# GpSimd's damage differences of an attention block: each lag as one run of 1024 - 8g elements in place of two rows of 512

## The chip, the cores and the metric

The kernel runs on one core of a Trainium2 chip. The metric is the device time of one execution in microseconds (us). Engines are named as in the profile: PE is TensorE's matmul, PEld its weight load, DVE is VectorE, ACT is ScalarE, POOL is GpSimd, SP is SyncE.

## The reference, cut to what matters

One transformer block on x of 16 batches x 512 positions x 128 channels: a windowed attention with 16 heads, then a gated MLP, each followed by a residual and a layer norm. The attention has no query-key product. For each head and each of 64 lags it takes the difference of two projected rows, sends it through two small GELU networks ("bond" and "damage"), and makes the logit of that lag from both:

```python
strain = disp_win - disp[:, :, :, None, :]            # 64 lags, 16 heads, 16 numbers each
bond_act   = gelu(strain @ W_strain + rel_emb @ W_pos)
damage_act = gelu(strain @ W_dmg + b_dmg)
logits = bond_act @ W_bond - 10.0 * sigmoid(damage_act @ W_dmg_out + b_dmg_out)
weights = softmax(where(cmask, logits, -inf))
x = layernorm(x + (weights @ val_win) @ W_cproj)
x = layernorm(x + mlp(x))       # silu gate, two 512x512 gelu layers, ternary weights
```

The multiplication by `W_dmg` is done once on the rows; what is left for each lag is a subtraction of two shifted copies, a GELU and a small matmul.

## The kernel before, in words

The 16 batches are 16 iterations. Each has 32 chunks of work for each kind (damage and bond); chunk c belongs to lag group g = c // 4 (0 to 7) and v = c % 4, and holds two lags, 8g + v and 8g + v + 4. A lag is 128 partitions (8 heads x 16 numbers) x two halves f of the heads x T = 512 positions. Lags of group g are useful in only 512 - 8g positions of each half.

For a damage chunk, GpSimd subtracts (`differences`, L491 to L506) into one of four slots of the ring `zp`; ScalarE applies GELU in place (`gelu`, L821); TensorE contracts the slot into the PSUM bank `LD` (`contract`, L946), and frees it by `g_used`. For a bond chunk the same goes through VectorE (L595), the ring `zv`, ScalarE L821 and the bank `LB`. ScalarE alternates damage and bond chunks, so it does 64 GELUs an iteration, and in between a tanh for each group (L826), the exponential (L836), and the MLP's functions (L840, L844, L850) of earlier batches. The MLP, the values and the output of batch b are done in iterations b + 1 to b + 3, in hand-written places between the chunks (tables `PE_MLP`, `ACT_AT`, `DVE_AT`, `POOL_AT`); every engine runs its own list in order, with semaphore waits. GpSimd has, besides the differences, two small steps for the layer norms in an iteration (`inverse_deviation`, L511 and L513).

GpSimd waits, before chunk c, until TensorE has used chunk c - 4, and before chunk 0 of an iteration until VectorE has written `dsub` for it (`copy_d`, L573). What it subtracts from or by is `dsub`, or for v = 0 and g > 0 the copy `dshift`, which lies two elements further on and is made by a DMA (L417) in each iteration. Chunk 0 of an iteration has only one lag (1024 elements); the other is constant.

Before the change every other chunk writes all 2 x 2 x 512 = 2048 elements of its slot. ScalarE and TensorE read w = T - 8g of each row of 512 (`slot_rows`, `chunk_parts`):

```python
def slot_rows(ring, n, size, c):
    _, _, w, first = chunk_parts(c)
    return ring[:, n % size, T * 2 * first:].rearrange("p (s t) -> p s t", t=T)[:, :, 0:w]
```

Of the kernel before, what the change touches and what calls it, by code (L numbers as in the profile page):

```python
# [26 lines left out]
P = 128  # L27
# [13 lines left out]
BOND, DMG = 0, 1  # L41
# [12 lines left out]
ZV_RING, ZP_RING = 4, 4  # L54
# [76 lines left out]
def block_kernel(nc, xT, x, W_dispT, W_val, relT, W_strain, W_pos, W_bond, W_dmg, b_dmg, W_dmg_out, b_dmg_out,  # L131
                 W_cproj, w1T, w1_s, w2T, w2_s, h1T, h1_s, h2T, h2_s, w3T, w3_s, out):
    B, T, C = x.shape
# [11 lines left out]
    with ctx:  # L145
        def sb(name, shape):
            return ctx.enter_context(nc.sbuf_tensor(name, shape, F32))
# [9 lines left out]
        zp = sb("zp", [P, ZP_RING, 2048])  # L157
# [5 lines left out]
        dsub = [sb(f"dsub{i}", [P, 2, T]) for i in range(2)]  # L163
        dshift = sb("dshift", [P, 2 + 2 * T])
# [103 lines left out]
        def iterations(body):  # L268

            for it in range(B + LAST_STAGE + 1):  # L270
                body(it, it % 2)

        def exists(it, stage):

            return 0 <= it - stage < B

        def at(p, it, v):

            return v % STEP == p and exists(it, v // STEP)
# [5 lines left out]
        def wait(eng, s, value):  # L285

            if value > 0:
                eng.wait_ge(s, value)

        def chunk_parts(c):  # L290
            g, v = c // 4, c % 4
            return g, v, T - 8 * g, (1 if c == 0 else 0)
# [4 lines left out]
        def pair_at(buf, kind, lag, dims):  # L297

            full = pair[buf][:, 2 * T * kind:]
            return bass.AP(pair[buf], full.offset + lag, [list(full.ap[0])] + dims)  # L300
# [145 lines left out]
        @block.gpsimd  # L446
        def _(pool):
            step = [0]

            def link(ins):  # L450
                step[0] += 1
                ins.then_inc(pool_const, 1)
                pool.wait_ge(pool_const, step[0])


            link(pool.memset(ident[:, :], 0.0))
            link(pool.affine_select(out=ident[:, :], in_=ident[:, :], compare_op=ALU.not_equal, fill=1.0, base=0,
                                    pattern=[[-1, P]], channel_multiplier=1))
            link(pool.memset(rep, 0.0))
            link(pool.affine_select(out=rep.rearrange("d (h o) -> d h o", h=HH), in_=rep.rearrange("d (h o) -> d h o", h=HH),  # L460
                                    compare_op=ALU.not_equal, fill=1.0, base=0, pattern=[[0, HH], [-1, BD]],
                                    channel_multiplier=1))
            link(pool.memset(perm[:, :], 0.0))
            pv = perm[:, :].rearrange("p (f h l) -> p f h l", f=2, l=8)
            link(pool.affine_select(out=pv, in_=pv, compare_op=ALU.not_equal, fill=1.0, base=0,
                                    pattern=[[-64, 2], [-1, 8], [-8, 8]], channel_multiplier=1))
            link(pool.memset(selm[:, :, :, :], 0.0))
            for v in range(4):
                sv = selm[:, :, v, 8 * v:8 * v + 8]
                link(pool.affine_select(out=sv, in_=sv, compare_op=ALU.not_equal, fill=1.0, base=0,  # L470
                                        pattern=[[-8, 2], [-1, 8]], channel_multiplier=1))

            link(pool.memset(m8[:, :], 1.0))
            link(pool.affine_select(out=m8[:, :], in_=m8[:, :], compare_op=ALU.is_ge, fill=0.0, base=0,
                                    pattern=[[-BD, HH]], channel_multiplier=1))
            link(pool.affine_select(out=m8[:, :], in_=m8[:, :], compare_op=ALU.is_ge, fill=0.0, base=BD - 1,
                                    pattern=[[BD, HH]], channel_multiplier=-1))

            link(pool.memset(gmax[:, 0:8], MASKED))
            link(pool.memset(gmax[:, 8 + T:], 0.0))  # L480
            link(pool.memset(mhalf[:, :], -0.5))
            link(pool.memset(epst[:, :], LN_EPS))
            assert step[0] == POOL_CONSTS

            pool.memset(xTv[:, :], 0.0).then_inc(later_zero, 1)
            pool.memset(vpad[:, :, :, :, :], 0.0).then_inc(later_zero, 1)

            def body(it, par):
                def differences(c):
                    g, v, w, first = chunk_parts(c)  # L490
                    if c == 0:  # L491
                        pool.wait_ge(d_copied, 2 * it + 2)
                        pool.wait_ge(dsub_ready, 2 * it + 2)
                    wait(pool, g_used, NACT * (it if c >= ZP_RING else it - 1) +
                         ACT_INDEX[(DMG, (c - ZP_RING) % NCH)] + 1)
                    n = 2 - first
                    later = pair_at(par, DMG, 8 * g + v + 4 * first, [[4, n], [T, 2], [1, T]])
                    if v == 0 and g > 0:
                        pool.wait_ge(dshift_in, 16 * (it + 1))
                        near = dshift[:, 2:2 + 2 * T].rearrange("p (f t) -> p f t", f=2)  # L500
                    else:
                        near = dsub[par][:, :, :]
                    now = near.unsqueeze(1).to_broadcast([P, n, 2, T])
                    o = zp[:, c % ZP_RING, 2 * T * first:].rearrange("p (i f t) -> p i f t", f=2, t=T)
                    first_in, second_in = (later, now) if v == 3 else (now, later)
                    pool.tensor_tensor(o, first_in, second_in, ALU.subtract).then_inc(zp_ready, 1)  # L506

                def inverse_deviation(b, var, stats, shifted_var, step_done, result, done):

                    pool.wait_ge(var, 4 * (b + 1))  # L510
                    pool.tensor_tensor(shifted_var[:, :], stats[:, :, 1], epst[:, :], ALU.add).then_inc(step_done, 1)  # L511
                    pool.wait_ge(step_done, b + 1)
                    pool.tensor_tensor(result[:, :], shifted_var[:, :], mhalf[:, :], ALU.pow).then_inc(done, 1)  # L513

                for k in range(NSLOT):
                    if exists(it, 0):
                        differences(k)
                    if at(2 * k, it, POOL_AT["rstd1"]) or at(2 * k + 1, it, POOL_AT["rstd1"]):
                        inverse_deviation(it - POOL_AT["rstd1"] // STEP, var_ready, mv, ve, rs_step, rstd, rstd_ready)
                    if at(2 * k, it, POOL_AT["rstd2"]) or at(2 * k + 1, it, POOL_AT["rstd2"]):  # L520
                        inverse_deviation(it - POOL_AT["rstd2"] // STEP, var2_ready, mv2, ve2, rs2_step, rstd2, rstd2_ready)

            iterations(body)
# [638 lines left out]
```

## Time and profile before

| | us |
|---|---|
| median of 3 runs | 2186.66 (2185.32 to 2187.46) |
| the profiled execution | 2185.52 |
| its span | 2183.8 |
| PE, ACT, POOL, DVE busy in it | 2040.6, 2012.7, 1954.9, 1828.7 |

The profiled execution lies 1.14 us below the median. Its span runs from the first instruction to the last; 1.7 us lie around it. Positions such as "at 140.85" are us from the span's start. An instruction on one engine may start some 0.1 us before the one ahead of it is written as ended, so busy times add up to slightly more than the time that they take.

### The profile page before, as it was taken

How to read it: one execution, taken by the hardware profiler on the slowest of the kernel's cores; microseconds unless marked ns; L12 is line 12 of the kernel's file. 1: busy time of each engine (PE TensorE's matmuls, PEld its weight loads, DVE VectorE, ACT ScalarE, POOL GpSimd, SP SyncE). 2: the span in 40 equal slices, each digit the busy share in tenths (PEclk: the TensorE clock that was granted, in tenths of full speed). 3: DMA queues.
4: the chain of work that ended last, by engine and by line, in shares of the span. 5: the costliest groups of instructions: out<-in, count | busy, mean ns of one | idle time of the engine just before them, and what ended most of it. 6: DMA issues, size and time to landing. Idle time of an engine off the chain costs nothing.

```text
span 2183.8 us, 47206 instructions
## 1 busy us (share of the span) xinstructions
PE 2040.6 (93%) x20438; PEld 846.7 (39%) x20438; DVE 1828.7 (84%) x2349; ACT 2012.7 (92%) x1428; POOL 1954.9 (90%) x600
## 2 busy tenths in 40 slices
PE   5667779999999999999999999999999999999887
PEld 1112224343434434343444434344443434344453
DVE  6787888988989898998989899898989989898521
ACT  5999999999999999999999999999999999999311
POOL 7999999999999999999999999999999999999000
PEclk9998999999999999999999999999999999999999
DMA  5001514252331515243241514225151522415250
GB/s 184 1 25 30 112 26 93 50 93 64 57 85 35 95 43 105 52 72 70 44 89 40 107 49 83 69 36 110 25 99 50 90 67 52 86 30 99 58 98 10
DMA packets 561359, 146.32 MB, mean 67 GB/s; under 512 B 531072, under 2 KB 548608, under 8 KB 560640
## 3 DMA queue, kind: packets, MB, share of 16 engines
q1 hardware_dynamic: 561152, 143.30, 32.4%
q8 instruction: 162, 2.65, 0.5%
q14 instruction: 45, 0.37, 0.1%
HBM read 88.15 MB, written 46.73 MB: 62 GB/s over the span
## 4 chain that ended last, share of the span: by engine, by line
PE 50%; ACT 33%; POOL 6%; DVE 5%; issue 4%; DMA 1%; SPq 0%; POOLq 0%; DVEq 0%
ACT zv L821 15%; ACT zp L821 14%; PE W L1049 12%; PE LB L946 12%; PE LD L946 10%; POOL zp L506 5%; PE W L1013 4%; PE W L1061 3%; PE W L1036 3%; PE W L989 2%; PE PD L989 2%; ACT hid L850 2%; DVE zv L595 2%; PE PD L903 1%; PE PA L903 1%
## 5 line engine op out<-in xcount | busy, mean ns | idle before, releaser
L595 DVE SCALAR_TENSOR_TENSOR zv<-pair,relR,PA 128x992 f32<-128x992 f32 (+7 forms) x1008 | 1186.8, 1213 | 25.2 <-PE LB L946 23.5
L506 POOL TENSOR_TENSOR zp<-dsub,pair 128x2048 f32<-128x2048 f32 (+1 forms) x272 | 1009.9, 3737 | 31.4 <-PE LD L946 18.2
L821 ACT ACTIVATE zp<-zp 128x1856 f32<-128x1856 f32 (+8 forms) x512 | 916.1, 1789 | 17.6 <-POOL zp L506 16.5
L821 ACT ACTIVATE zv<-zv 128x1856 f32<-128x1856 f32 (+8 forms) x512 | 915.1, 1787 | 0.0
L946 PE MATMUL LD<-zp,ctr 128*32 128x496 f32 (+7 forms) x4032 | 522.7, 582 | 43.1 <-ACT th L826 21.6
L946 PE MATMUL LB<-zv,ctr 128*32 128x496 f32 (+7 forms) x4032 | 522.1, 581 | 23.6 <-ACT zv L821 22.6
L506 POOL TENSOR_TENSOR zp<-pair,dsub 128x2048 f32<-128x2048 f32 x128 | 489.3, 3823 | 6.5 <-PE LD L946 6.3
L506 POOL TENSOR_TENSOR zp<-dshift,pair 128x2048 f32<-128x2048 f32 x112 | 428.0, 3821 | 29.2 <-PE LD L946 28.0
L1049 PE MATMUL W<-hid,h1t 128*128 128x512 f32 x512 | 247.9, 614 | 1.2 <-ACT hid L850 0.7
L1049 PE MATMUL W<-hid,h2t 128*128 128x512 f32 x512 | 240.8, 606 | 0.0
L946 PEld LDWEIGHTS LD<-zp,ctr 128*32 128x32 f32 x4032 | 112.2, 110 | 298.3 <-issue 181.9
L946 PEld LDWEIGHTS LB<-zv,ctr 128*32 128x32 f32 x4032 | 99.7, 109 | 268.9 <-issue 151.5
L628 DVE SCALAR_TENSOR_TENSOR logit<-th,LB 128x512 f32<-128x512 f32 x128 | 87.7, 685 | 106.1 <-PE LB L946 71.6
L850 ACT ACTIVATE hid<-W 128x512 f32<-128x512 f32 x128 | 74.9, 585 | 78.8 <-PE W L1049 77.9
L1049 PEld LDWEIGHTS W<-hid,h2t 128*128 128x128 f32 x512 | 91.5, 189 | 144.0 <-issue 133.1
L1049 PEld LDWEIGHTS W<-hid,h1t 128*128 128x128 f32 x512 | 88.5, 189 | 149.4 <-issue 146.1
L511 POOL TENSOR_TENSOR ve<-mv,epst 128x4 f32<-128x4 f32 x32 | 6.5, 202 | 152.8 <-DVE mv L689 152.8
L1013 PEld LDWEIGHTS W<-band,vpad 128*32 128x32 f32 x4096 | 71.2, 110 | 73.1 <-issue 66.6
L826 ACT ACTIVATE th<-LD,bcol 128x512 f32<-128x512 f32 (+7 forms) x128 | 84.0, 656 | 6.7 <-PE LD L946 6.7
L1013 PE MATMUL W<-band,vpad 128*32 128x64 f32 x4096 | 81.6, 220 | 5.8 <-DMA band<-band_scratch 5.8
L989 PE MATMUL W<-perm,logit 128*128 128x128 f32 x512 | 72.2, 285 | 15.5 <-ACT logit L836 11.8
L661 DVE TENSOR_TENSOR logit<-logit,PD 128x512 f32<-128x512 f32 (+7 forms) x128 | 77.9, 651 | 9.8 <-PE PD L978 9.3
(114 smaller groups left out, 1785.7 us busy)
## 6 DMA issues: line engine op xcount, KB each, us to landing
band<-band_scratch SPq DMA_DIRECT2D x128, 512.0 KB, 4.6
band_scratch<-ev SPq DMA_DIRECT2D x128, 256.0 KB, 3.7
dshift<-dsub SPq DMA_DIRECT2D x16, 512.0 KB, 4.4
band_scratch<-logit SPq DMA_DIRECT2D x4, 1152.0 KB, 13.1
shift_buf<-gmax SPq DMA_DIRECT2D x32, 130.0 KB, 2.4
xTp<-in_xT SPq DMA_DIRECT2D x16, 256.0 KB, 4.6
xTv<-shift_buf SPq DMA_DIRECT2D x16, 256.0 KB, 3.3
xTv<-in_xT SPq DMA_DIRECT2D x16, 256.0 KB, 2.6
```

Of the source, the lines that this page charges most:

```text
L506: pool.tensor_tensor(o, first_in, second_in, ALU.subtract).then_inc(zp_ready, 1)
L595: ins = dve.scalar_tensor_tensor(out=z[:, i, :, 0:w], in0=pair_at(par, BOND, lag, [[T, 2], [1, w]]), scalar=relR[:, 63 - lag:64 - lag], in ...
L628: dve.scalar_tensor_tensor(out=logit[buf][:, T * g:T * g + T], in0=th[:, :], scalar=-5.0, in1=LB[:, :], op0=ALU.mult, op1=ALU.add).then_in ...
L661: ins = dve.tensor_tensor(lv[:, g, 0:w], lv[:, g, 0:w], W[BANK["maxB"]][:, 8 * g:], ALU.subtract)
L821: act.activation(z, z, ACT.Gelu, bias=0.0, scale=sign).then_inc(g_ready, 1)
L826: act.activation(th[:, 0:T - 8 * g], LD[:, 0:T - 8 * g], ACT.Tanh, bias=bcol[:, 0:1], scale=0.5).then_inc(tanh_done, 1)
L850: act.activation(dst[:, ob, :], W[BANK[name]][:, :], ACT.Gelu, bias=0.0).then_inc(w_free[BANK[name]], 1)
L946: mm = pe.matmul(bank[32 * q:32 * q + 32, 0:w], ctr[:, kind, v, :], src, start=(c % 4 == 0), stop=(c % 4 == 3))
L989: mm = pe.matmul(w[:, P * g:P * g + P], logit[buf][:, c0:c0 + P], perm[:, :], start=True, stop=True)
L1013: mm = pe.matmul(w[32 * q:32 * q + 32, t], lhs, band[:, k % 2, 4 * q + h, :], start=(h == 0), stop=(h == 3))
L1036: done(name, pe.matmul(w[:, :], wt[:, P * hb:P * hb + P], yT[:, :], start=True, stop=True))
L1049: mm = pe.matmul(w[:, :], wt[:, kb, P * ob:P * ob + P], src[:, kb, :], start=(kb == 0), stop=(kb == KB - 1))
```

## The change

For each of the two lags of a chunk, GpSimd takes the two halves (512 + 512, adjacent in `pair`, in `dsub` or `dshift`, and in the slot) as one run, and ends it at 1024 - 8g, which is where the useful part of the second half ends. The end of the first half is still written. What is no longer written (8g elements of each lag) is what no engine reads.

```diff
                     n = 2 - first
-                    later = pair_at(par, DMG, 8 * g + v + 4 * first, [[4, n], [T, 2], [1, T]])
+                    run = 2 * T - 8 * g
+                    later = pair_at(par, DMG, 8 * g + v + 4 * first, [[4, n], [1, run]])
                     if v == 0 and g > 0:
                         pool.wait_ge(dshift_in, 16 * (it + 1))
-                        near = dshift[:, 2:2 + 2 * T].rearrange("p (f t) -> p f t", f=2)
+                        near = dshift[:, 2:2 + run]
                     else:
-                        near = dsub[par][:, :, :]
-                    now = near.unsqueeze(1).to_broadcast([P, n, 2, T])
-                    o = zp[:, c % ZP_RING, 2 * T * first:].rearrange("p (i f t) -> p i f t", f=2, t=T)
+                        near = dsub[par][:, :, :].rearrange("p f t -> p (f t)")[:, 0:run]
+                    now = near.unsqueeze(1).to_broadcast([P, n, run])
+                    o = zp[:, c % ZP_RING, 2 * T * first:].rearrange("p (i x) -> p i x", x=2 * T)[:, :, 0:run]
                     first_in, second_in = (later, now) if v == 3 else (now, later)
                     pool.tensor_tensor(o, first_in, second_in, ALU.subtract).then_inc(zp_ready, 1)
```

No instruction moves on any engine, and none is added or removed. On POOL, the chunks from the second group of an iteration on have another shape. These are POOL's rows of chunks 0 to 8 of an iteration before the change (`zp` is the ring, `pair` the projected rows):

```order
L506 TENSOR_TENSOR zp<-dsub,pair 128x1024
L506 TENSOR_TENSOR zp<-dsub,pair 128x2048 x2
L506 TENSOR_TENSOR zp<-pair,dsub 128x2048
L506 TENSOR_TENSOR zp<-dshift,pair 128x2048
L506 TENSOR_TENSOR zp<-dsub,pair 128x2048 x2
L506 TENSOR_TENSOR zp<-pair,dsub 128x2048
L506 TENSOR_TENSOR zp<-dshift,pair 128x2048
```

The same nine chunks after it; a line was added above, so L506 became L507:

```order
L507 TENSOR_TENSOR zp<-dsub,pair 128x1024
L507 TENSOR_TENSOR zp<-dsub,pair 128x2048 x2
L507 TENSOR_TENSOR zp<-pair,dsub 128x2048
L507 TENSOR_TENSOR zp<-dshift,pair 128x2x1016
L507 TENSOR_TENSOR zp<-dsub,pair 128x2x1016 x2
L507 TENSOR_TENSOR zp<-pair,dsub 128x2x1016
L507 TENSOR_TENSOR zp<-dshift,pair 128x2x1008
```

Chunks 0 to 3 are the same instruction as before. From chunk 4 on the output is two runs in place of one of 2048, and each run is shorter by 8 elements a group, down to 968.

## Rows read from the trace of the kernel before

**Rows 1.** The page's first part: busy us of each engine, share, instructions.
```profile
PE 2040.6 (93%) x20438; PEld 846.7 (39%) x20438; DVE 1828.7 (84%) x2349; ACT 2012.7 (92%) x1428; POOL 1954.9 (90%) x600
```

**Rows 2.** Stretches: length; PE, PEld, DVE, ACT, POOL busy; granted clock; DMA.
```profile
15.00:140.00 125.00, 81.32 (x507) 15.78 (x507) 90.07 (x86) 109.80 (x69) 118.37 (x32) 0.89 0.16 62
140.00:261.00 121.00, 87.86 (x960) 30.47 (x959) 99.58 (x107) 119.10 (x77) 119.24 (x33) 0.94 0.33 64
...
1140.00:1266.00 126.00, 125.20 (x1278) 52.64 (x1277) 113.39 (x146) 125.57 (x90) 122.07 (x37) 1.00 0.34 68
```

**Rows 3.** Waits of ACT from 0 to 420 us: total, times, longest.
```profile
ACT zp L821 <- POOL zp L506: 16.5, 16, 9.3
...
ACT th L826 <- PE LD L946: 3.0, 4, 1.0
ACT hid L840 <- PE W L1028: 1.1, 1, 1.1
```

**Rows 4.** Waits of ACT, and below of POOL, from 400 to 2000 us.
```profile
ACT th L826 <- PE LD L946: 3.6, 12, 0.3
...
POOL zp L506 <- PE LD L946: 47.8, 38, 2.1
```

**Rows 5.** POOL by shape: busy us, mean ns; idle before.
```profile
L506 POOL TENSOR_TENSOR zp<-dsub,pair 128x2048 f32<-128x2048 f32 x256 | 972.6, 3822 | 19.3 <-PE LD L946 18.2
...
L506 POOL TENSOR_TENSOR zp<-dsub,pair 128x1024 f32<-128x1024 f32 x16 | 38.1, 2382 | 12.1 <-DVE dsub L573 12.0
...
L511 POOL TENSOR_TENSOR ve<-mv,epst 128x4 f32<-128x4 f32 x32 | 6.5, 202 | 152.8 <-DVE mv L689 152.8
```

**Rows 6.** POOL in order of time, iterations 0 and 1: start, us, [idle before].
```profile
35.31 3.82 POOL L506 TENSOR_TENSOR zp<-dshift,pair 128x2048 f32<-128x2048 f32 x1 [1.21 <-PE LB L946]
39.08 3.82 POOL L506 TENSOR_TENSOR zp<-dsub,pair 128x2048 f32<-128x2048 f32 x1
...
140.85 9.95 POOL L506 TENSOR_TENSOR zp<-dsub,pair 128x1024 f32<-128x1024 f32 x3
...
197.40 3.81 POOL L506 TENSOR_TENSOR zp<-pair,dsub 128x2048 f32<-128x2048 f32 x1 [1.34 <-PE LD L946]
...
209.21 3.81 POOL L506 TENSOR_TENSOR zp<-dsub,pair 128x2048 f32<-128x2048 f32 x1 [0.30 <-PE LD L946]
...
262.01 9.98 POOL L506 TENSOR_TENSOR zp<-dsub,pair 128x1024 f32<-128x1024 f32 x3
```

**Rows 7.** The DMA that fills `dshift`: its issues, and its time to landing.
```profile
L417 SPq DMA_DIRECT2D dshift<-dsub x16: 475/500/1281, 21.5 to 1900.9; - x16
...
DMA to landing us min/median/max: 3.5/4.4/13.7
```

**Rows 8.** ACT in order of time: end of iteration 0, then iteration 1 into 2.
```profile
140.95 1.72 ACT L821 ACTIVATE zp<-zp 128x1824 f32<-128x1824 f32 x1 [0.43 <-POOL zp L506]
...
260.23 1.73 ACT L821 ACTIVATE zv<-zv 128x1824 f32<-128x1824 f32 x1
262.11 1.73 ACT L821 ACTIVATE zp<-zp 128x1824 f32<-128x1824 f32 x1 [0.15 <-POOL zp L506]
...
268.25 1.91 ACT L821 ACTIVATE zp<-zp 128x2048 f32<-128x2048 f32 x1 [0.38 <-POOL zp L506]
...
279.57 1.89 ACT L821 ACTIVATE zp<-zp 128x2016 f32<-128x2016 f32 x1
```

**Rows 9.** ACT in order of time at the same place of iteration 9.
```profile
1152.65 1.90 ACT L821 ACTIVATE zp<-zp 128x2048 f32<-128x2048 f32 x1
1154.45 1.90 ACT L821 ACTIVATE zv<-zv 128x2048 f32<-128x2048 f32 x1
1156.25 1.90 ACT L821 ACTIVATE zp<-zp 128x2048 f32<-128x2048 f32 x1
```

**Rows 10.** DVE writes the second half of `dsub` for iterations 1 and 2.
```profile
136.83 0.75 DVE L573 TENSOR_SCALAR dsub<-PD,cols 128x512 f32<-128x512 f32 x1
...
258.82 0.75 DVE L573 TENSOR_SCALAR dsub<-PD,cols 128x512 f32<-128x512 f32 x1
```

## The prediction

> **What bounds the kernel now.** I began with the busy times of the page: four engines lie between 84% and 93% of the span, and POOL is third [rows 1]. Such a list names no bound, so I cut the span by iterations [rows 2]. The reader is to compare ACT and POOL there. In iteration 9, one of thirteen that look alike, ACT is busy for 125.57 of 126.00 us, PE for 125.20 and POOL for 122.07. In the first stretch ACT has 109.80 of 125.00 and POOL 118.37; in the second, before the MLP's work has started, they are level (119.10 and 119.24 of 121.00).
>
> The waits say which of the two holds the other up, by stretch. From 400 to 2000 us, ACT waits for POOL not once; its only wait is 3.6 us for PE, in 12 parts. POOL waits 47.8 us for PE to free a slot of the ring [rows 4]. So in steady state ACT sets the pace, PE close behind, and POOL has its work ready early. The 16.5 us that ACT waits for POOL all lie before 420 us [rows 3]; 9.3 of them are the very first chunk, which comes when the setup lets it.
>
> So only the first iterations can change, and there I read the two engines in order of time. In iteration 0 POOL runs without a gap from chunk 5 (39.08) to chunk 0 of the next iteration (140.85) [rows 6]: no wait is noted between, so it alone sets the pace. ACT waits 0.43 us for the last chunk, at 140.95 [rows 8]. In iteration 1 the exponential stops ACT, POOL fills the ring and waits (1.34 at 197.40, 0.30 at 209.21), and ACT then catches up with it just at the end: 0.15 us at 262.11, 0.38 at 268.25 [rows 6, 8].
>
> **The change, part by part.**
>
> *What is removed.* Groups 1 to 7 have 4 chunks each. A chunk has two lags and loses 2 x 8g = 16g of its 2048 elements, so an iteration loses 4 x 16 x (1 + ... + 7) = 1792 elements. Group 0, and with it the short chunk 0, is unchanged.
>
> *The price of an element.* The trace has no POOL subtraction of between 1024 and 2048 elements, so I bound it. An instruction of 2048 takes 3822 ns, and one of 4 elements on the same engine 202 ns [rows 5]: the line through both is 3620 / 2044 = 1.77 ns an element. Without any fixed part it is 3822 / 2048 = 1.87 ns, the upper bound. Through the 1024-element chunk it is (3822 - 2382) / 1024 = 1.41 ns, the lower one; but that line would leave 940 ns fixed, where a whole 4-element instruction takes 202. So I take 1.77: 16g elements are 28.3g ns, from 28 ns in group 1 to 198 in group 7, and an iteration is 1792 x 1.77 = 3.17 us shorter on POOL (bounds 2.52 and 3.34). The GPSIMD Engine Reference of the Trainium skill (Elementwise, side-by-side cycle accounting) has about 2.6 cycles an element at 1.2 GHz and 4497 ns for 2048 elements. Row 3822 is 15% below that; by the page's price the estimate would be 1792 x 2.17 = 3.88 us, and the whole gain 5.1. The measured row decides.
>
> *The new shape.* The output becomes two runs instead of one of 2048; both inputs were already two runs, since the second lag starts 4 elements further on and reads the same `dsub` again. The trace has no POOL instruction with a split output. From above, the nearest row for a worse price is the 1024-element chunk: (2382 - 202) / 1020 = 2.14 ns an element. From below it is 0, as the split inputs of the 2048 row cost nothing that can be told from its rate. I take 0 and make the other end a rival.
>
> *Iteration 0.* All 28 shortened chunks lie in the gapless run, so POOL ends iteration 0 earlier by 3.17 us. ACT follows whole: in group 7 its wait of 0.43 us a chunk (0.53 with the 0.1 us by which neighbours usually overlap) is more than the 0.20 that the chunk loses, so POOL stays the slower one. Chunk 4 starts at 35.31 as before: the DMA into `dshift` is issued at 21.5 and took at most 13.7 us, which is 35.2 [rows 7], and the wait noted as one for PE was for it. At the end POOL needs `dsub`, there at 136.83 + 0.75 = 137.58, while chunk 0 began at 140.85 [rows 6, 10]: 3.27 us of cover, and VectorE itself moves forward with ACT, whose tanh it waits for. **Term A: 3.17 us.**
>
> *Iteration 1.* ACT is its own bound from about 160 to 262 us, so this adds nothing; it starts and runs 3.17 us earlier. POOL is held by the ring at chunk 18 (209.21), and from there gains 2 x 0.113 + 4 x (0.142 + 0.170 + 0.198) = 2.27 us more before iteration 2.
>
> *Into iteration 2.* That lead removes the waits with which ACT now comes out of iteration 1. At 262.11 these are 0.15 + 0.10 of lost overlap = 0.25; at 268.25 they are 0.38 + 0.10 = 0.48; and from there to 279.57 ACT follows POOL at 11.32 us for three chunks, where in iteration 9 it takes 3.60 for one [rows 8, 9]: 11.32 - 10.80 = 0.52. The cover is enough: POOL's chunk 0 would start at 262.01 - 3.17 - 2.27 = 256.57, `dsub` is there at 258.82 + 0.75 - 3.17 = 256.40, chunk 1 is done by 262.7, and ACT wants it at 268.25 - 3.17 - 0.25 - 0.48 = 264.35. **Term B: 1.25 us.**
>
> *Iterations 2 to 15, and the end.* ACT bound, PE close; a POOL that is faster by 3.17 us an iteration only waits longer for the ring: 13 x 3.17 = 41 us go there. The 1-us layer-norm steps between its chunks keep their place. After the last chunk POOL has no such work. **Term C: 0.**
>
> *Sum.* 3.17 + 1.25 = 4.4 us. The profiled execution of 2185.52 would become 2181.1; from the median, which is 1.14 higher, 2186.66 - 4.4 = **2182.3 us**, or 0.20% less. 0.2%, about what a measurement of this kernel can tell from no change, is 4.37 us. The forecast lies on that line, so the two sides share its chance.
>
> **The rivals.**
>
> 1. *The gain is lost.* POOL's time might follow something other than the elements written, or PE's lulls in the first iterations, where the granted clock is 0.89 and 0.94 rather than 1.00 [rows 2], might lengthen by what POOL gives. For it: ACT's waits for PE in iterations 0 to 2 are 3.0 and 1.1 us [rows 3], as large as the whole gain. Against it: 1024 elements do take less than 2048. Gain 0 to 2 us, 2184.7 to 2186.7.
>
> 2. *The lulls shrink with it.* The same 4.1 us could fall away if PE is fed sooner. Up to 8.5 us gained, down to 2178.2. Against it: the exponential that makes the largest of these lulls stays.
>
> 3. *Slower: the split output costs.* If the 28 instructions ran at 2.14 ns an element, one of 1984 (their mean) would take 0.20 + 4.25 = 4.45 us instead of 3.82, or 0.63 more; 17.6 us an iteration. POOL's busy 122.07 would become 139.7, above ACT's 125.6, and set the pace: 13 x 14 + 2 x 17.6 = 217 us, about 2404. It decides from far below that. In iterations 0 and 1 POOL has no reserve, so 0.09 us more on each of 28 instructions already costs 2.5 us in each, together 0.2%; from (125.6 - 122.1) / 28 = 0.13 us on it is the bound everywhere. For it: the only other shape on record has a rate 21% worse. Against it: that shape has no split output, but one run everywhere, and starts 4 elements off, as no other chunk does.
>
> 4. *POOL sets the pace throughout.* 16 x 3.17 = 51 us, 2136. Against it: not one wait for POOL between 400 and 2000 us.
>
> **How the numbers follow.** Forecast 0.70, with a range of its own of 2181.3 to 2183.8 (price bounds, plus half a microsecond either way for PE's lulls). Half of it is beyond 0.2%. Rival 1: 0.15. Rival 2: 0.05. Rival 3: 0.08. Rival 4: 0.02. Faster by over 0.2%: 0.35 + 0.05 + 0.02 = 0.42; within 0.2%: 0.35 + 0.15 = 0.50; slower: 0.08. The range that leaves out rival 3 and rival 4, and takes in most of rival 2 and all of rival 1, is 2178.5 to 2187.3.
>
> **What would show it.** On POOL's rows: 3.79 us in group 1, 3.62 in group 7, 3.82 in group 0. Its busy time falls by 16 x 3.17 = 51 us, to 1904, and its wait for PE's slots grows by about 41. Chunk 0 of iteration 1 starts at 137.7 instead of 140.85, of iteration 2 near 256.6 instead of 262.01. ACT's waits for POOL in the first 420 us fall, and those after 262 are gone; the steady period stays. The prediction is wrong if the shapes of 1016 to 968 don't lie on one line with 2048, if ACT waits for POOL after 300 us, or if the 4.4 us are there at 300 us and gone at the end.

## The result, and the profile after

| | before | after |
|---|---|---|
| median of 8 runs each | 2186.43 us (2184.59 to 2187.46) | 2180.71 us (2179.84 to 2182.87) |
| ratio to before | | 0.9975, 95% interval 0.9967 to 0.9983 |
| the profiled execution's span | 2183.8 us | 2179.6 us |

The change makes the kernel 0.25% faster, 5.7 us between the medians; the interval of the ratio (0.17% to 0.33%) has the line of 0.2% inside it, so on which side of that line the change lies stays open. The spans of the two profiled executions differ by only 4.2 us, so single executions stray by more than a microsecond, and the steps have to be read at places inside the trace.

The page's busy times after the change, to be held against [rows 1]: POOL has 1905.6 us in place of 1954.9; PE, DVE and ACT are the same to about 1 us, PE's weight loads (PEld) have 3 us more.

```profile
PE 2040.2 (94%) x20438; PEld 849.8 (39%) x20438; DVE 1828.5 (84%) x2349; ACT 2011.6 (92%) x1428; POOL 1905.6 (87%) x600
```

POOL's instructions by shape, as in [rows 5]; one line for each of five lengths (at each length all v are alike to about 0.01 us):

```profile
L507 POOL TENSOR_TENSOR zp<-dsub,pair 128x2048 f32<-128x2048 f32 x32 | 121.5, 3820 | 0.0
L507 POOL TENSOR_TENSOR zp<-dsub,pair 128x2032 f32<-128x2032 f32 x32 | 120.6, 3790 | 0.0
...
L507 POOL TENSOR_TENSOR zp<-dsub,pair 128x1984 f32<-128x1984 f32 x32 | 118.3, 3699 | 27.7 <-PE LD L947 27.7
...
L507 POOL TENSOR_TENSOR zp<-dsub,pair 128x1936 f32<-128x1936 f32 x32 | 115.1, 3620 | 0.0
...
L507 POOL TENSOR_TENSOR zp<-dsub,pair 128x1024 f32<-128x1024 f32 x16 | 37.9, 2371 | 38.1 <-DVE dsub L574 38.1
```

The lengths lie on one line: 200 ns for 112 elements, 1.79 ns each. The two runs of the output cost nothing on top.

POOL in order of time, as in [rows 6]: chunk 4 of iteration 0, chunk 0 of iterations 1 and 2, and of iteration 9:

```profile
35.04 3.79 POOL L507 TENSOR_TENSOR zp<-dshift,pair 128x2032 f32<-128x2032 f32 x1 [0.98 <-DMA dshift<-dsub]
...
137.50 6.19 POOL L507 TENSOR_TENSOR zp<-dsub,pair 128x1024 f32<-128x1024 f32 x2
...
257.04 6.15 POOL L507 TENSOR_TENSOR zp<-dsub,pair 128x1024 f32<-128x1024 f32 x2
...
1135.09 6.14 POOL L507 TENSOR_TENSOR zp<-dsub,pair 128x1024 f32<-128x1024 f32 x2 [2.00 <-DVE dsub L574]
```

From chunk 4 to the next chunk 0 POOL takes 102.46 us, where it took 105.54: 3.08 less. ACT at the places of [rows 8], and the first chunk of iterations 3 and 15:

```profile
137.60 1.73 ACT L822 ACTIVATE zp<-zp 128x1824 f32<-128x1824 f32 x1 [0.24 <-POOL zp L507]
...
258.36 1.72 ACT L822 ACTIVATE zp<-zp 128x1824 f32<-128x1824 f32 x1
...
264.01 1.91 ACT L822 ACTIVATE zp<-zp 128x2048 f32<-128x2048 f32 x1
...
274.81 1.89 ACT L822 ACTIVATE zp<-zp 128x2016 f32<-128x2016 f32 x1
...
386.54 1.05 ACT L822 ACTIVATE zp<-zp 128x1024 f32<-128x1024 f32 x1
...
1895.03 1.05 ACT L822 ACTIVATE zp<-zp 128x1024 f32<-128x1024 f32 x1
```

The first four lines are earlier than [rows 8] by 3.35, 3.75, 4.24 and 4.76 us, and the waits for POOL that stood at 262.11 and 268.25 are gone. The last two stood at 391.69 and 1900.24 before:

```profile
391.69 1.04 ACT L821 ACTIVATE zp<-zp 128x1024 f32<-128x1024 f32 x1
...
1900.24 1.05 ACT L821 ACTIVATE zp<-zp 128x1024 f32<-128x1024 f32 x1
```

They are 5.15 and 5.21 us earlier. So in this pair of executions the whole gain is there at the start of iteration 3, and twelve more iterations, with POOL shorter by 3 us in each, add 0.06 us together. ACT's waits up to 420 us, and POOL's from 400 to 2000, to be held against [rows 3, 4]:

```profile
ACT zp L822 <- POOL zp L507: 13.3, 9, 9.3
...
ACT th L827 <- PE LD L947: 2.5, 4, 0.9
ACT hid L841 <- PE W L1029: 0.8, 1, 0.8
...
POOL zp L507 <- PE LD L947: 61.5, 52, 2.2
POOL zp L507 <- DVE dsub L574: 24.3, 12, 2.4
```

In steady state POOL's spare time shows up as two kinds of wait: 13.7 us more for the ring, and 24.3 us, 2 us an iteration, for `dsub` before chunk 0.

### The profile page after: what moved, and what is told of

Same layout as the page of the kernel before. It is cut to its first block, busy times and chain, and to the rows that moved or that the text cites. A ratio compares the mean times of both kernels' runs of the same rounds, so it can differ in the third digit from the quotient of the medians.

```text
span 2179.6 us, 47206 instructions
## 1 busy us (share of the span) xinstructions
PE 2040.2 (94%) x20438; PEld 849.8 (39%) x20438; DVE 1828.5 (84%) x2349; ACT 2011.6 (92%) x1428; POOL 1905.6 (87%) x600
## 4 chain that ended last, share of the span: by engine, by line
PE 50%; ACT 34%; POOL 5%; DVE 5%; issue 4%; DMA 2%; SPq 0%; POOLq 0%; DVEq 0%
ACT zv L822 16%; ACT zp L822 14%; PE W L1050 12%; PE LB L947 11%; PE LD L947 10%; POOL zp L507 5%; PE W L1014 4%; PE W L1062 3%; PE W L1037 3%; PE W L990 2%; PE PD L990 2%; ACT hid L851 2%; DVE zv L596 1%; PE PD L904 1%; PE PA L904 1%
## 5 line engine op out<-in xcount | busy, mean ns | idle before, releaser
L507 POOL TENSOR_TENSOR zp<-dsub,pair 128x2016 f32<-128x2016 f32 (+8 forms) x272 | 984.5, 3638 | 67.0 <-DVE dsub L574 38.1
L507 POOL TENSOR_TENSOR zp<-pair,dsub 128x2048 f32<-128x2048 f32 (+7 forms) x128 | 475.8, 3717 | 12.3 <-PE LD L947 12.3
L507 POOL TENSOR_TENSOR zp<-dshift,pair 128x2032 f32<-128x2032 f32 (+6 forms) x112 | 414.8, 3703 | 29.6 <-PE LD L947 28.6
L990 PE MATMUL W<-perm,logit 128*128 128x128 f32 x512 | 72.3, 286 | 16.9 <-ACT logit L837 11.5
## 6 DMA issues: line engine op xcount, KB each, us to landing
band_scratch<-logit SPq DMA_DIRECT2D x4, 1152.0 KB, 13.1
```

The lines of the kernel that those rows point to most:

```text
L990: mm = pe.matmul(w[:, P * g:P * g + P], logit[buf][:, c0:c0 + P], perm[:, :], start=True, stop=True)
```

## The experiments

**Where the gain is made.** The shortening was confined to the first two iterations, and then to all the others. The first edit (the second has `it >= 2`):

```diff
-                    run = 2 * T - 8 * g
+                    run = 2 * T - 8 * g if it <= 1 else 2 * T
```

> The runs are shortened in iterations 0 and 1 alone; iterations 2 to 15 subtract 2048 elements as before. Theory (POOL has no reserve in the first two iterations and ACT sets the pace later): the whole gain stays, 5 to 6 us less than before, as much as the whole change gave (5.7 between the medians), and chunk 0 of iteration 3 on ACT starts near 386.5 as with the whole change. Rival (POOL sets the pace in every iteration): two sixteenths of the gain, under 1 us. Rival (the gain is that of the lulls of PE or of the tail): chunk 0 of iteration 1 would not be early.

> The other part: shortened from iteration 2 on, iterations 0 and 1 as before. Theory: nothing, within 1 us of before, although POOL is busy for 14 x 3.2 = 45 us less. ACT's chunk 0 of iterations 1 and 2 starts at 144.2 and 265.4 as before; POOL's waits grow by about the 45 us. Rival (POOL sets the pace throughout): most of the 5.7 us are here.

Iterations 0 and 1 alone: 2181.35 us against 2185.86 of the kernel before beside it, ratio 0.9981 (0.9972 to 0.9990). All others alone: 2186.58, ratio 1.0002 (0.9993 to 1.0011). ACT's first chunk of iteration 3 in the first, and then in the second:

```profile
385.74 1.04 ACT L822 ACTIVATE zp<-zp 128x1024 f32<-128x1024 f32 x1
```

```profile
391.80 1.04 ACT L822 ACTIVATE zp<-zp 128x1024 f32<-128x1024 f32 x1
```

Two iterations make 4.5 us, a little under the 5 to 6 expected, and the interval of their ratio overlaps that of the whole change; the fourteen others make no gain that shows. The early 385.74 is in part a chunk 4 of iteration 0 that could start at 34.03, where the change had 35.04 (see the last section). The waits of POOL in the second, from 400 to 2000 us, are those of the full change:

```profile
POOL zp L507 <- PE LD L947: 61.5, 52, 2.2
POOL zp L507 <- DVE dsub L574: 24.2, 12, 2.3
```

So POOL does not set the pace throughout.

**The split output by itself.** A single run, with 8 elements left out from group 1 on:

```diff
-                    run = 2 * T - 8 * g
+                    run = 2 * T - (4 if g > 0 else 0)
```

> From group 1 on each lag is a run of 1020, so the output is split in two as in the change, but only 8 elements of 2048 are left out. Theory (a split output costs nothing): 3.81 us an instruction (3.82 less 8 x 1.79 ns), the time of before within its spread. Rival (part of the gain is that a split is cheaper, or part of it is eaten by the split): an instruction off 3.81 by more than 0.02 us.

POOL by shape in this kernel, the split shape and the one run of 2048:

```profile
L507 POOL TENSOR_TENSOR zp<-dsub,pair 128x2040 f32<-128x2040 f32 x224 | 847.1, 3800 | 20.9 <-PE LD L947 19.2
...
L507 POOL TENSOR_TENSOR zp<-dsub,pair 128x2048 f32<-128x2048 f32 x32 | 121.5, 3820 | 0.0
```

3800 ns is within 0.01 us of the line's 3806: a split is free. The time of this one run, 2185.74 us, is that of before. Still its chunk 0 of iteration 1 came on ACT at 142.53, where it stood at 144.20 before, and only 0.4 us of that can be the elements; the other 1.3 is the start of chunk 4, at 34.01 instead of 35.31, to which the last section comes back.

**What made the 1024-element chunk dear.** The v = 0 chunks were taken from `dsub` in place of its displaced copy, in the changed kernel:

```diff
-                        near = dshift[:, 2:2 + run]
+                        near = dsub[par][:, :, :].rearrange("p f t -> p (f t)")[:, 0:run]
```

> The changed kernel, but the chunks with v = 0 subtract from dsub itself, not from the copy that lies two elements further on; the copy is still made and waited for, so nothing else differs. Asked: which property of the 1024-element chunk makes its rate 2.14 ns an element, on which the prediction's rival of a costly shape rested. If it is the place (its two inputs start a multiple of 4 elements apart), the seven v = 0 chunks of an iteration go to 2.14 ns an element, 4.5 us instead of 3.7, and POOL's iteration grows by 7 x 0.75 = 5 us: in iterations 0 and 1 that is 5 us and something less more, later it stays within POOL's reserve, so the kernel is 4 to 8 us slower than with the change, about the time of before. If it is the single run, the v = 0 chunks stay at 3.6 to 3.8 us and the time is that of the change.

POOL in order of time at the start of iteration 3: chunk 3, chunks 4 to 6 in one line, chunk 7:

```profile
399.21 3.82 POOL L507 TENSOR_TENSOR zp<-pair,dsub 128x2048 f32<-128x2048 f32 x1
402.98 12.08 POOL L507 TENSOR_TENSOR zp<-dsub,pair 128x2032 f32<-128x2032 f32 x3
414.98 3.83 POOL L507 TENSOR_TENSOR zp<-pair,dsub 128x2032 f32<-128x2032 f32 x1
```

Three chunks take 12.00 us from start to start; two of them are the usual 3.74, so the v = 0 chunk takes 4.52. It is the place, not the single run. The kernel came to 2191.36 us, ratio 1.0023 (1.0013 to 1.0032) to before, and 10.6 above the 2180.81 of the kernel with late memsets that ran beside it (below) and has the time of the change; expected were 4 to 8. Against the trace of the change, ACT's first chunk is 4.79 us later in iteration 1, 6.45 in iteration 2 and 8.50 in iteration 3 (395.04 instead of 386.54), so more was lost after iteration 0 than expected. Nothing is added after iteration 3, though POOL is busy for 124.07 of 126 us in iteration 9; the spans of the two profiled executions differ by 8.8 us, and the rest of the 10.6 lies between the medians and these executions.

**POOL's reserve**, the time that it idles in an iteration of the steady state. A memset behind each difference, from iteration 2 on, and then in iterations 0 and 1 alone:

```diff
                     pool.tensor_tensor(o, first_in, second_in, ALU.subtract).then_inc(zp_ready, 1)
+                    if it >= 2:
+                        pool.memset(spare[:, c % 8, :], 0.0)
```

> The changed kernel with one memset of 128x8 (0.10 us on POOL) behind each difference, from iteration 2 on; its result is read by nothing. Theory (POOL has a reserve there of some 6.7 us an iteration, 0.2 us a chunk): the time of the change, 5 to 6 us under before. Rival (POOL is on the path in steady state): 14 x 3.2 = 45 us more.

> The same memset, in iterations 0 and 1 alone: 32 x 0.10 = 3.2 us more on POOL in each. Theory (no reserve there): iteration 0 gets longer by about 3, and the lead into iteration 2 goes as well, so 4 to 5 us of the change's 5.7 are lost and the time is within 1.5 us of before. Rival (the gain came from elsewhere): the time of the change.

Late: 2180.81 us, ratio 0.9974 (0.9966 to 0.9983), the time of the change. First: 2184.25, ratio 0.9986 (0.9977 to 0.9995), 3.4 more than late and 2.2 less than before. The direction is as expected, the size was not, and the rows say why (the kernel with memsets in iterations 0 and 1, at the end of iteration 0):

```profile
135.93 3.64 POOL L508 TENSOR_TENSOR zp<-pair,dsub 128x1936 f32<-128x1936 f32 x1
139.48 0.13 POOL L510 MEMSET spare<- 128x8 f32 x1
139.54 2.42 POOL L508 TENSOR_TENSOR zp<-dsub,pair 128x1024 f32<-128x1024 f32 x1
```

With a memset of 0.13 us between them, two differences start 3.61 us apart, where it was 3.57 without: it costs 0.04, as the records of neighbours on POOL overlap. Some 1.2 us an iteration were added, not 3.2, and the late kernel was therefore a weak test of the reserve.

**A stronger test.** A longer memset, of 128x256, was to use up the reserve from iteration 2 on, but SBUF had no room for it, so it has no time. In its place, the kernel before with the dear v = 0 chunks from iteration 2 on:

```diff
-                        near = dshift[:, 2:2 + 2 * T].rearrange("p (f t) -> p f t", f=2)
+                        near = (dshift[:, 2:2 + 2 * T].rearrange("p (f t) -> p f t", f=2) if it <= 1 else
+                                dsub[par][:, :, :])
```

> The kernel before (2048 elements throughout), but from iteration 2 on the v = 0 chunks subtract from dsub itself, which the run before this one showed to cost 2.17 ns an element instead of 1.77: 7 x 0.8 = 5.6 us more on POOL in an iteration. POOL was busy there for 122.1 of 125.7 us, so its reserve is 3.6. Theory (POOL becomes the bound when the reserve is used up): the period goes from 125.7 to between 127 and 128, and 13 iterations make 17 to 30 us more than before. The changed kernel with the same dear chunks kept its period, POOL at 124.1 of 125.7. Rival (POOL's idle time is no reserve, the ring's waits are part of a cycle that any slower POOL lengthens): the changed kernel would have shown it; here it would be over 60 us.

2207.84 us, ratio 1.0097 (1.0083 to 1.0111): 21 us more. Its waits of ACT from 400 to 2000 us, and the stretch of iteration 9 as in [rows 2]:

```profile
ACT zp L822 <- POOL zp L507: 16.0, 37, 0.7
ACT th L827 <- PE LD L947: 2.4, 12, 0.2
```

```profile
1140.00:1266.00 126.00, 124.08 (x1269) 51.37 (x1268) 112.34 (x145) 124.48 (x90) 125.84 (x37) 1.00 0.34 68
```

Now POOL is the full one and notes no wait between 400 and 2000 us, ACT waits for it, and the first chunk of ACT moves from 392.56 in iteration 3 to 1918.03 in iteration 15, a period of 127.12 instead of 125.71. So POOL's idle time in steady state is a reserve that can be spent to its end. The same dear chunks in the changed kernel left the period at 125.71.

**A version that beats both.** Each of the four rows cut to what is read, in place of two runs:

```diff
-                    later = pair_at(par, DMG, 8 * g + v + 4 * first, [[4, n], [T, 2], [1, T]])
+                    later = pair_at(par, DMG, 8 * g + v + 4 * first, [[4, n], [T, 2], [1, w]])
...
-                    now = near.unsqueeze(1).to_broadcast([P, n, 2, T])
+                    now = near.unsqueeze(1).to_broadcast([P, n, 2, w])
```

> Each of the four rows of a chunk is cut to the 512 - 8g elements that are read, so a chunk loses 32g elements and not 16g, in four runs instead of two. If only elements cost (1.79 ns each by the changed kernel's rows: 200 ns for 112), group 7 takes 3.42 us and an iteration is 6.4 us shorter on POOL; ACT then sets the pace in iteration 0 too. What ACT loses to POOL after the first groups of iteration 0 adds up to about 7 us in the kernel before, so 7 to 7.5 us less than before, 1.5 to 2 less than the change. If a run's start costs, the instruction takes longer than that line says: with 0.1 us for each of two more runs, nothing is left over the change in groups 1 to 7.

> The four rows cut to 512 - 8g once more, beside the changed kernel on the same chip. Theory: 2 to 3 us less than the change (ACT's first chunk of iteration 3 starts at 384.0 in one, 386.5 in the other), 7 to 8 less than before. Rival: the two are alike, and the first run's lead of 1.7 us was chance.

> The changed kernel itself, to stand beside the one with four cut rows: 5 to 6 us less than before.

The first time 2179.00 us, ratio 0.9968 (0.9956 to 0.9981). The second time 2176.86, ratio 0.9961 (0.9948 to 0.9975), with the change beside it at 2182.55, 0.9980 (0.9971 to 0.9990). Both times it is the faster one, by 1.7 us (against the change's median of an earlier session) and 5.7 us (beside it). The intervals of the ratios still touch, but beside each other no run of one reaches those of the other (2176.20 to 2179.87, 2180.15 to 2183.76). In the traces ACT's first chunk of iteration 3 is 2.5 and 2.4 us earlier than with the change (384.02 and 383.46, against 386.54 and 385.84), as expected; what makes the medians differ by 5.7 is not shown. POOL by shape, the last group:

```profile
L506 POOL TENSOR_TENSOR zp<-dsub,pair 128x1824 f32<-128x1824 f32 x32 | 108.9, 3426 | 0.0
```

Four runs of 456 elements lie on the same line (3820 - 224 x 1.79 = 3419 ns): a row's start costs under 0.01 us. What is left of ACT's waits for POOL up to 420 us, in the second of these runs, is 13.1 us in 4 parts: 9.3 before the very first chunk, 3.55 before two more of the first chunks of iteration 0, and 0.23 in iteration 1:

```profile
ACT zp L821 <- POOL zp L506: 13.1, 4, 9.3
```

## Why the prediction was right, and where it was not

The forecast was 2182.3 us, the median is 2180.71; 5.7 us were gained where 4.4 were forecast. The median lies 0.6 us below the forecast's own range (2181.3 to 2183.8) and inside the whole one. Beyond the bounds of the price that range allowed half a microsecond for PE's lulls, and measurements stray by more: in a later session the change lay 4.2 us under the kernel before beside it (2182.55 and 2186.74). So the 1.3 us over the forecast is not established as an effect of the change.

*The price of an element* was 1.77 ns, measured 1.79; 3.79 us in group 1 and 3.62 in group 7 came as written. The Trainium skill's GPSIMD Engine Reference (Elementwise, side-by-side cycle accounting) has 4497 ns for 2048 elements. The trace has 3820 ns; only the dear chunks are near the page's figure. In the kernel that has them from iteration 2 on, 354 instructions have a mean of 4039 ns; 256 of them are cheap ones of 3822 ns, which leaves 4.6 us for each of the 98 dear ones:

```profile
L507 POOL TENSOR_TENSOR zp<-dsub,pair 128x2048 f32<-128x2048 f32 x354 | 1417.4, 4039 | 1.4 <-PE LD L947 1.4
```

*Term A*: 3.17 us forecast, 3.08 measured on POOL between chunk 4 and chunk 0. ACT came 3.35 earlier, the other 0.27 being a chunk 4 that could start sooner (35.04 instead of 35.31), which is not the change's doing. The two experiments on iterations show the place.

*Term B*: 1.25 us forecast; between the starts of ACT's chunk 0 of iteration 1 and chunk 4 of iteration 2 the lead (by how much ACT is earlier than before the change) grew from 3.35 to 4.76, so 1.41. The three waits that it was made of are gone in the trace.

*Term C* was 0. The thirteen iterations of the steady state did give nothing, and the forecast of why was half wrong. About 41 us of POOL's time were to go into waiting for the ring. In fact 13.7 did, and 24.3 went into a wait for `dsub`. The step that failed is that a faster POOL only waits longer for the ring: it left out `dsub`, whose cover of 3.27 us was read in iteration 0, and a POOL that is ahead in steady state comes 2 us before `dsub`. It cost nothing, as ACT takes chunk 0 of iteration 9 at 1140.77 and POOL began it at 1135.09.

*Iteration 2* was part of this term, and there 0.39 us more came in, between 274.81 and 386.54. ACT's wait behind PE at the first MLP step shrank there from 1.05 to 0.81; its waits for the tanh's matmul did not shrink in iteration 2 (the fall from 3.0 to 2.5 in all is one wait of iteration 0, 1.01 to 0.43). This points the way of the second rival, in small, but it is not shown to be the change: in the second trace of the changed kernel the wait at the MLP step is 0.21 and the lead at iteration 3 is 5.85, so two executions of one kernel differ by more than the 0.39 us.

```profile
385.84 1.06 ACT L822 ACTIVATE zp<-zp 128x1024 f32<-128x1024 f32 x1
```

*The end*: at the last exponential the lead of the profiled pair had shrunk from 5.21 to 4.22 us (2055.02 to 2050.80), and the span shows that. The medians have 5.7. The lead falls to 3.14 at ACT's last wait for a batch's row maxima and then partly comes back. That wait before, with the change, and in the second trace of the change:

```profile
2042.22 0.59 ACT L831 ACTIVATE gmax<-PD 16x512 f32<-16x512 f32 x1 [9.58 <-PE PD L969]
```

```profile
2039.08 0.59 ACT L832 ACTIVATE gmax<-PD 16x512 f32<-16x512 f32 x1 [11.66 <-PE PD L970]
```

```profile
2036.69 0.59 ACT L832 ACTIVATE gmax<-PD 16x512 f32<-16x512 f32 x1 [9.79 <-PE PD L970]
```

With the shorter wait the second trace keeps a lead of 5.53 at the last exponential (2049.49). Of the twelve traces six have 9.6 to 9.8 us there and six 11.4 to 11.7; the kernel shortened from iteration 2 on, as slow as before, has 11.5. So the loss at the end is not the change's; why the wait has two lengths is open.

*The rival of a costly shape* fell on both counts: split outputs are free, and the dear 1024-element chunk is so by its place. Its threshold of 3.6 us an iteration was only bracketed. Seven dear chunks cost some 5.5 us an iteration (7 x 0.78): in the kernel before that is more than POOL's reserve of 3.6, and every iteration became longer; in the changed kernel it is less than the reserve of 6.7 (125.7 less the 119.0 that POOL is busy), and the period stayed.

## What to carry to other kernels

Before pricing a shorter instruction, find the stretches in which its engine works without a gap or another engine waits for it: here they lie in two iterations of sixteen, and these alone paid. Elsewhere the saved time is reserve, which shows as waits of that engine, and not always for the partner that one expects. An engine's share of the span (90% for POOL) tells neither; the gapless run and the first wait behind it do.

## What the runs showed of the hardware

A POOL subtraction of two SBUF rows costs 1.77 to 1.79 ns an element when its second input starts 1 or 2 elements further (counted modulo 4) than its first, which is what the displaced copy and the swapped inputs of v = 3 bring about, and 4.52 us instead of 3.74 (from start to start) for 2032 elements when they start a multiple of 4 apart. Only these places were run. Number and length of the runs did not matter, down to four runs of 456 elements.

The DMA into `dshift` in iteration 0 lands at an absolute time that differs between executions: chunk 4 started at 34.01, without a wait, in the kernel with the split alone, at 35.04 with the change and at 35.59 in the kernel shortened from iteration 2 on. POOL has no reserve there, so these 1.6 us reach the later iterations and belong to any comparison of two single traces. Whether they reach the measured time is not shown: the kernel with the split alone led by 1.67 us at chunk 0 of iteration 1 and by 1.21 at the last exponential (2053.81), but its span of 2184.0 us is no shorter than that of before.

```profile
34.01 3.81 POOL L507 TENSOR_TENSOR zp<-dshift,pair 128x2040 f32<-128x2040 f32 x1
```

```profile
35.59 3.82 POOL L507 TENSOR_TENSOR zp<-dshift,pair 128x2048 f32<-128x2048 f32 x1 [1.53 <-DMA dshift<-dsub]
```
